# A first stage written out in a searched order, with softmax over two batches at once and its last turns mixed with the LSTM

### Which function is being tuned?

```python
x = _layernorm(x + attention(x, W, adj))         # 4 heads of 32, mask where adj == 0
h = relu(einsum('ts,bsh->bth', adj, x @ Wg0 + bg0))
h = relu(einsum('ts,bsh->bth', adj, h @ Wg1 + bg1))
for p in range(1, 5):                            # windows of p nodes
    last = lstm_last(Wih[p-1], Whh[p-1], bih[p-1], bhh[p-1], windows(h, p))
    h = h.at[:, last node of each window].set(last)
x = _layernorm(x + h)
```

### What does the change do?

The first stage has no loop any more: 16 turns are written out, each engine in a new order and with longer lags (the last graph product stands 9 turns behind the projections, not 6), and the operations of the last groups are mixed by hand-fixed lists with the first LSTM steps, up to step 5 of the first pair. A table says which PSUM bank each product takes and whose reader it waits for. The maximum, the shift and the sum of the softmax take two batches in one instruction; the shifted scores go to `pr`, where the exponential is taken in place, and `sc` is gone. Waits that other waits cover are left out. The split projections begin with group 1, not 3. All copies of `y2` are ScalarE's and all residual sums GpSimd's, and the constants not needed at once come over ScalarE's queue. The arithmetic is otherwise the same.

```diff
@@ -29,8 +28,19 @@
...
-USES = ("h2", "y1", "q", "k", "v", "t0", "t1", "t2", "t3", "h1", "ot", "pv", "y2")
-LAGS = {"q": 0, "k": 0, "v": 0, "t0": 2, "t1": 2, "t2": 2, "t3": 2, "pv": 2, "ot": 3, "y1": 5, "h1": 5, "y2": 5, "h2": 6}
+LOOP_USES = (("ot", 4), ("h1", 7), ("pv", 3), ("y1", 6), ("v", 0), ("t0", 2), ("t1", 2),
+             ("t3", 2), ("y2", 8), ("t2", 2), ("k", 0), ("q", 0), ("h2", 9))
...
+TURNS = 16
+XR_LAG = 3
+FIRST_SPLIT = 1
...
-            sc = s1("sc", [D, 2, GW])
...
-            mx = s1("mx", [D, GB, HEADS])
+            mx = s1("mx", [D, 2, HEADS, 2])
...
-                def body(it, j):
-                    def turn(use):
-
-                        g, m = lagged(it, j, LAGS[use])
-                        bank_free(pe, it, use)
-                        return g, m, bank(m, use)
-
-                    fixed = isinstance(it, int)
-                    if holds(it, 6):
-                        second_layer_h(*turn("h2"))
...
-                    if holds(it, 0):
-                        queries(*turn("q"))
-                        keys(*turn("k"))
-                        _, m, to = turn("v")
-                        values(m, to)
-                    if holds(it, 2):
-                        for b in range(GB):
-                            g, m, to = turn(f"t{b}")
...
-                def drain(last):
-
-                    banks = [psum[:, n, :] for n in range(8)]
-
-                    def of(back):
-
-                        return last - back, (last - back) % UNROLL
...
-                    pe.wait_ge(att_ready, last - 1)
-                    transposes_of_p(*of(0), 0, banks[6])
-                    pe.wait_ge(h1_added, last - 3)
-                    transposes_of_p(*of(0), 1, banks[5])
...
+            def empty_bank(pe, use, g):
+
+                left(pe, place_of[use, g], place_before[use, g])
+                return bank(use, g)
...
+                    need(pe, shifted[1], g)
+                    for h in range(HEADS):
+                        nc.tensor.matmul(psum[:, h, :], ident_bf[:], mask_bf[:].rearrange("p b k -> p (b k)"),
+                                         start=True, stop=False)
+                    pe.wait_ge(q_ready, g + 1)
+                    pe.wait_ge(k_ready, g + 1)
...
+                pe.wait_ge(wq_in, 16)
+                for it in range(TURNS):
+                    attention_rows(it - 4)
+                    first_layer_h(it - 7)
+                    probs_times_v(it - 3)
+                    first_layer_y(it - 6)
+                    values(it)
+                    scores(it - 1)
+                    transposes_of_p(it - 2, 0)
+                    transposes_of_p(it - 2, 1)
+                    transposes_of_p(it - 2, 3)
+                    second_layer_y(it - 8)
+                    transposes_of_p(it - 2, 2)
+                    keys(it)
+                    queries(it)
+                    second_layer_h(it - 9)
+
+                attention_rows(12)
+                probs_times_v(13)
+                first_layer_y(10)
+                second_layer_y(8)
...
+                probs_times_v(14)
+                first_layer_h(10)
+                pe.wait_ge(w1_in, 16)
+                taken_over(4)
+                one_token(1, 0, 0, "I")
+                second_layer_y(9)
+                first_layer_h(11)
+                second_layer_h(8)
...
+                taken_over(5)
+                one_token(1, 0, 0, "O")
+                one_token(0, 0, 1, "IG")
+                attention_rows(15)
+                one_token(1, 0, 1, "I")
+                one_token(0, 0, 1, "O")
+                second_layer_h(9)
+                one_token(1, 0, 1, "GO")
+                half_hi(0, 0, 0, "G")
+                first_layer_y(12)
+                half_hi(0, 0, 0, "O")
+                second_layer_h(10)
+                half_lo(0, 0, 0, "G")
+                first_layer_y(13)
...
+                def exps(g, b):
+                    if absent(g):
+                        return
+                    act.wait_ge(shifted[b // 2], g + 1)
+                    nc.scalar.activation(pr[:, g % 2, b, :], pr[:, g % 2, b, :], ACT.Exp).then_inc(exp_ready[b], 1)
...
+                for it in range(TURNS):
+                    copy_of_k(it)
+                    copy_of_q(it)
+                    normalized_x1(it - 4)
+                    exps(it - 1, 1)
+                    exps(it - 1, 0)
+                    copy_of_ot(it - 2)
+                    copy_of_y1(it - 5)
+                    store_x1(it - 4)
+                    exps(it - 1, 3)
+                    exps(it - 1, 2)
+                    relu_of_h1(it - 6)
+                    copy_of_pt(it - 1, 0)
+                    copy_of_pt(it - 1, 1)
+                    copy_of_pt(it - 1, 3)
+                    copy_of_y2(it - 7)
+                    copy_of_pt(it - 1, 2)
+                    relu_of_h2(it - 9)
...
-                def max_of(g, b):
-                    if b == 0:
-                        dve.wait_ge(score_mm, g + 1)
-                    nc.vector.tensor_reduce(mx[:, b, :], scores_of(b), AX.X, ALU.max).then_inc(max_ready, 1)
-
-                def shift(g, b):
-                    n = g * GB + b
-                    dve.wait_ge(max_ready, n + 1)
-                    need(dve, exp_ready, n - 1)
-                    nc.vector.tensor_tensor(sc[:, b % 2, :].rearrange("p (h k) -> p h k", h=HEADS), scores_of(b),
-                                            mx[:, b, :].unsqueeze(2).to_broadcast([D, HEADS, D]),
-                                            ALU.subtract).then_inc(shifted, 1)
...
-                def add_h1_bias(g, m, of):
-                    dve.wait_ge(h1_mm, g + 1)
-                    need(dve, y2_mm, g - 1)
-                    nc.vector.tensor_tensor(h1a[:, m % 2, :].rearrange("p (b t) -> p b t", b=GB),
-                                            of.rearrange("p (b t) -> p b t", b=GB),
-                                            bias0[:].unsqueeze(1).to_broadcast([D, GB, D]),
-                                            ALU.add).then_inc(h1_added, 1)
...
+                def scores_of(pair):
+
+                    return psum[:, 0:HEADS, pair * 2 * D:(pair + 1) * 2 * D].rearrange("p h (b k) -> p h b k", b=2)
+
+                def max_of(g, pair):
+                    if absent(g):
+                        return
+                    dve.wait_ge(score_mm, g + 1)
+                    nc.vector.tensor_reduce(mx[:, pair], scores_of(pair), AX.X, ALU.max).then_inc(max_ready[pair], 1)
+
+                def shift(g, pair):
+                    if absent(g):
+                        return
+                    dve.wait_ge(max_ready[pair], g + 1)
+                    nc.vector.tensor_tensor(pr[:, g % 2, 2 * pair:2 * pair + 2, :].rearrange("p b (h k) -> p h b k", h=HEADS),
+                                            scores_of(pair), mx[:, pair].unsqueeze(3).to_broadcast([D, HEADS, 2, D]),
+                                            ALU.subtract).then_inc(shifted[pair], 1)
...
+                def sums(g, pair):
+                    if absent(g):
+                        return
+                    for b in (2 * pair, 2 * pair + 1):
+                        dve.wait_ge(exp_ready[b], g + 1)
+                    nc.vector.tensor_reduce(den[:, g % 4, pair * 2 * HEADS:(pair + 1) * 2 * HEADS],
+                                            pr[:, g % 2, 2 * pair:2 * pair + 2, :].rearrange("p b (h k) -> p (b h) k", h=HEADS),
+                                            AX.X, ALU.add).then_inc(den_ready[pair], 1)
...
+                def add_h1_bias(g):
+                    if absent(g):
+                        return
+                    dve.wait_ge(h1_mm, g + 1)
...
+                for it in range(TURNS):
+                    scaled_attention(it - 4)
+                    shift(it - 2, 1)
+                    add_h1_bias(it - 7)
+                    sums(it - 3, 0)
+                    x1_statistics(it - 4)
+                    copy_of_v(it)
+                    inverse_sums(it - 3)
+                    x1_moments(it - 4)
+                    sums(it - 2, 1)
+                    max_of(it - 1, 0)
+                    max_of(it - 1, 1)
+                    shift(it - 1, 0)
+                    add_h2_bias(it - 9)
```

More of the change, by code:

```diff
@@ L186, in bank @@
[L186 to L215, removed]
@@ L217, in slot_dmas, with absent, places, take @@
-            def slot_dmas(g, m):
-                return (g - m) * 8 + 16 * (m // 2)
+            def absent(g):
+                return not 0 <= g < groups
+            def places():
+                at, before, last = {}, {}, {}
+                def take(use, g, to):
+                    at[use, g], before[use, g] = to, last.get(to)
+                    last[to] = (use, g)
+                for it in range(TURNS):
+                    for n, (use, lag) in enumerate(LOOP_USES):
+                        if not absent(it - lag):
+                            take(use, it - lag, GB + (it + n) % GB)
```

(323 more changed lines are left out.)

952 lines of the change are left out of this document (369 added, 583 removed), and 7 rows, old and new, of the table LAST_USES.

### What did one profiled run look like?

The page is one execution under the profiler, slowest core; times in us unless marked ns, Lnnn a source line. Parts: engine busy times, 40 slices in busy tenths (PEclk is TensorE's granted clock), DMA queues, the critical chain, the costliest instruction groups (busy, mean ns, idle before and its releaser), DMA issues.

```text
span 496.9 us, 10729 instructions
## 1 busy us (share of the span) xinstructions
PE 459.7 (93%) x3629; PEld 382.2 (77%) x3644; DVE 413.2 (83%) x1014; ACT 377.8 (76%) x764; POOL 121.6 (24%) x167
## 2 busy tenths in 40 slices
PE   6788999999999988977999999999999999999971
PEld 3566887888888776636899778998779987799961
DVE  2989999999999996554787898887998879988874
ACT  1466788888888887863777788878898777987764
POOL 1654544444444233110000133000230001320004
PEclk9899999999999999997999999999999999999995
DMA  5502321121111111100000001000101001010012
GB/s 154 170 23 66 106 66 65 65 65 65 63 63 63 44 44 65 42 1 0 2 0 2 1 1 42 2 2 1 42 3 42 1 2 42 2 44 1 2 43 84
DMA packets 10702, 19.81 MB, mean 40 GB/s; under 512 B 1568, under 2 KB 2464, under 8 KB 10656
## 3 DMA queue, kind: packets, MB, share of 16 engines
q1 hardware_dynamic: 8352, 15.03, 9.2%
q10 hardware_dynamic: 2304, 4.20, 2.2%
HBM read 10.83 MB, written 4.19 MB: 30 GB/s over the span
## 4 chain that ended last, share of the span: by engine, by line
PE 71%; ACT 11%; DVE 11%; issue 5%; DMA 1%; POOL 0%; ACTq 0%; DVEq 0%; SPq 0%; POOLq 0%
PE psum L1016 24%; PE psum L1018 17%; PE psum L1027 6%; PE psum L289 3%; DVE sc L640 3%; PE psum L349 3%; PE psum L356 3%; PE psum L307 3%; ACT pr L467 3%; PE psum L333 2%; ACT pt L473 2%; PE psum L283 2%; PE psum L325 2%; ACT h1a L497 2%; DVE mx L634 1%
## 5 line engine op out<-in xcount | busy, mean ns | idle before, releaser
L929 ACT ACTIVATE k_or_gates<-psum,b_lstm 128x256 f32<-128x256 f32 (+2 forms) x312 | 159.1, 562 | 37.3 <-PE psum L1018 24.4
L1016 PE MATMUL psum<-h_split,w_hi 128*128 128x256 f32 (+2 forms) x576 | 148.7, 320 | 1.9 <-DVE h_split L982 1.8
L1016 PEld LDWEIGHTS psum<-h_split,w_hi 128*128 128x128 f32 x576 | 102.8, 190 | 11.1 <-DVE h_split L982 2.3
L1018 PE MATMUL psum<-h_step_split,w_hi 128*128 128x256 f32 (+2 forms) x384 | 102.1, 328 | 4.7 <-DVE h_step_split L982 4.5
L1016 PE MATMUL psum<-h_split,w_lo 128*128 128x256 f32 (+2 forms) x288 | 87.6, 308 | 0.0
L1018 PEld LDWEIGHTS psum<-h_step_split,w_hi 128*128 128x128 f32 x384 | 67.2, 190 | 11.9 <-DVE h_step_split L982 5.9
L937 ACT ACTIVATE tanh_c<-cell 128x512 f32<-128x512 f32 (+2 forms) x88 | 45.0, 511 | 22.6 <-DVE cell L956 12.7
L1018 PE MATMUL psum<-h_step_split,w_lo 128*128 128x256 f32 (+2 forms) x192 | 59.5, 314 | 0.0
L1016 PEld LDWEIGHTS psum<-h_split,w_lo 128*128 128x128 f32 x288 | 54.9, 191 | 3.6 <-issue 2.4
L1587 POOL TENSOR_TENSOR h_split<-h_all,h_split 128x512 fp32r<-128x512 f32 x8 | 12.1, 1510 | 171.0 <-DVE h_split L982 171.0
L467 ACT ACTIVATE pr<-sc 128x512 f32<-128x512 f32 x64 | 38.8, 640 | 18.2 <-DVE sc L640 18.2
(11 more groups left out here) (92 smaller groups left out, 839.4 us busy)
## 6 DMA issues: line engine op xcount, KB each, us to landing
xt<-x_cols SPq DMA_DIRECT2D x16, 256.0 KB, 2.9
xr<-x_rows SPq DMA_DIRECT2D x16, 256.0 KB, 2.8
x_rows<-x ACTq DMA_DIRECT2D x16, 256.0 KB, 3.2
out<-out_sb SPq DMA_DIRECT2D x7, 512.0 KB, 2.6
w_raw<-w_ih SPq DMA_DIRECT2D x3, 256.0 KB, 3.4
w_raw<-w_hh SPq DMA_DIRECT2D x3, 256.0 KB, 3.8
out<-out_sb SPq DMA_DIRECT2D x2, 256.0 KB, 2.0
w_in<-w_ih SPq DMA_DIRECT2D x1, 256.0 KB, 4.4
```

The lines of the kernel that those rows point to most:

```text
L929: nc.scalar.activation(gates[c][:, GATE[gate], 0:n], psum[:, BANK[c][GATE[gate]], 0:n], ACT.Tanh if gate == "G" else ACT.Sigmoid, bias=b_l ...
L1016: return nc.tensor.matmul(shaped(bank, slot)[:, batches], weights, h_view(h_split[c][:, x_part], slot)[:, batches], **flags)
L1018: return nc.tensor.matmul(bank, weights, h_step_split[c][:, x_part, 0:width(slot)], **flags)
```

### How fast was the old version?

| | before |
|---|---|
| median of 3 runs | 500.43 us (500.39 to 500.54) |
| the profiled execution | 498.54 us, span 496.9 us |
| PE busy | 459.7 us (93%) |
| DVE busy | 413.2 us (83%) |
| ACT busy | 377.8 us (76%) |
| POOL busy | 121.6 us (24%) |
| share of PE in the chain that ended last | 71% |
| share of ACT, of DVE in it | 11%, 11% |

### Did it help?

Run time went down by 4.0%.

The changed kernel takes 479.33 us (median of 4 runs, 478.24 to 479.52) against 500.41 us for the kernel before in the same comparison (median of 4 runs). The ratio is 0.9595, with a 95% interval from 0.9579 to 0.9610 (the two medians by themselves give 0.958): 4.0% faster. The profiled execution took 478.24 us, its span is 476.3 us; before it was 496.9 us, so the two profiles lie 20.6 us apart.

A forecast was written before the change was run, and what follows sets the result against it. TensorE was taken to bound the kernel, the change paying as far as it closes PE's gaps. Gains of 1.5 + 2 + 1.4 + 7 = 11.9 us, less 1.5 us for new waits, gave 490 us, range 482 to 499.

The forecast's parts named there:

- that term: Hand-over from first stage to LSTM: mixing LSTM steps of both chains into the last groups wins back 7 us of 12.
- pool of 12 us: Hand-over, 176.9 to 240 us: 9.2 us of idle PE plus about 3 us for a granted clock of 0.95.
- The share won: Hand-over: mixing should win back 7 of 12 us, since independent work stands beside every wait.
- The clock: Hand-over, 176.9 to 240 us: granted clock 0.95 against 1.00, worth about 3 us.
- Steady turns: Some ten first-stage turns of 11.70 us: PE has only 0.2 us a turn to give back, about 1.5 us.
- the merged softmax: VectorE in the first stage: six merged pairs save 0.5 us a turn at most, off the path in steady turns.
- The filling: First 59 us, PE idle for 11.7 us: shorter softmax and constants loaded earlier may win 2 us.
- the earlier constants: First 59 us, some 5 us of PE's idle time being the first load: with VectorE's shorter softmax may win 2 us.
- Split projections: Groups 1 and 2: 1.39 us in place of two plain products at 1.05 us each, 1.4 us saved together.
- The tax for new waits: Whole kernel: 1.5 us taken off the 11.9 us of gains for new waits in fixed orders.
- The way to the slow side: In-order waits for late results, 0.5 us a turn over 16 turns, hand-over half won: 503 us; slower overall had chance 0.09.
- the 0.09 us: VectorE softmax sums: the most a merged pair saves, from 0.68 us for one alone against 0.59 us for each further.

### Why was the prediction wrong?

The measured 479.3 us lie below the range. The mechanism was named: TensorE bounds the kernel, its gaps at the hand-over from the first stage to the LSTM are the largest, and mixing fills them. The step that failed is the size of that term. It was put at 7 us out of a pool of 12 us; the runs give about 15 us. With 14.9 us in place of 7 us the same sum gives 482.1 us, and without the 1.5 us taken off for new waits 480.6 us.

- **Main cause of the outcome.** LSTM steps of both chains stand between the dependent operations of the last groups. With that mixing alone taken back the kernel takes 498.2 us, as slow as the kernel before (ratio 1.0006 against 0.9595). With only steps 2 to 5 taken back it takes 493.1 us. So mixing the steps 2 to 5 is worth 14.5 us and mixing the one-token steps 0 and 1 another 5 us.
- **The pool was too small.** It was 9.2 us of idle PE between 176.9 and 240 us plus 3 us for the clock. That counts a matmul as busy from start to end, with short waits between overlapping ones hidden. The start-to-start time of each kind of matmul where nothing disturbs it shows them: by it the kernel before takes 65.7 us (175.8 to 241.5) for 50 us of work there, 15.7 us too many, and the changed one 50.8 us. The weight loads hinted at it: 39.3 us in 63.1 us, 62%, against 86% in the LSTM stage behind. The Trainium skill, page "Perfetto Trace Analysis", section "Identifying the Most-Contended Engine", says that the busy share of matmuls is not a good measure of how close a kernel is to the roofline, because matmuls are pipelined, and names the busy share of the weight loads as one to use. The trace agrees: PE's busy share there was 85%, where start-to-start times give 76% (50 of 65.7 us), and after the change the weight loads rose to 77% (35.9 of 46.9 us from 176 us on) in the same kind of mixture. The page's reason is that pipelined instructions look smaller in the trace; here the error went the other way, the busy time being larger than the work.
- **The share won was too small as well, and this was the larger error.** The forecast let the fixed lists win 7 of the 12 us. They leave next to nothing: PE is busy for all of the 46.9 us from 176 us on, and 14.9 of the 15.7 us are won.
- **The clock was taken for more than it is.** 3 us of the pool were its. With eight products whose result nobody reads put into two waits of the kernel before, its two half-clock stretches at the hand-over go, and it gains 0.7 us, an estimated 1.5 us if the fillers' delay is added back. At half clock PE was partly just slower at reaching the next wait: in the first stretch, 3.4 us long, it is idle for 0.8 us once the clock is full.
- **Steady turns: 1.5 us forecast, 2.2 us measured.** The turn fell from 11.70 to 11.33 us, below the 11.50 us of PE's busy time, for the same reason: the second layer's first product counted as 1.13 us of busy time, and in the changed kernel the next product starts 0.89 us after it. That the merged softmax is off this path was right: with one batch per instruction again the turn is still 11.33 us. Its size was right too: put at up to 0.5 us of VectorE a turn, it measures 0.37 to 0.48 us.
- **The filling: 2 us forecast, 1 to 2 us measured,** and partly by luck. No gain of the earlier constants shows: PE's first product starts at 4.92 us instead of 4.00 us and the first group's scores at 13.35 us instead of 10.54 us, for the first load lands later and the values of group 1 now stand ahead of them too. The profiled execution of the changed kernel has no half-clock stretch in the filling, where the kernel before has one of 3.4 us. With one batch per softmax instruction the steady turns begin 2.9 us later; some 1.4 us of that are the longer softmax, the rest a half-clock stretch.
- **Split projections: 1.4 us forecast, about 0.6 us possible.** The plain product was priced at 1.05 us, from a row that is 0.2 us longer than the product needs. Undisturbed it takes 0.86 us, so two cost 1.72 us against 1.39 us, 0.33 us a group.
- **The tax for new waits, 1.5 us, did not come.** The chain that ended last is PE for 90% of the span. The way to the slow side, an engine waiting in order in every turn, did not come either, the turn being 11.33 us; its 503 us were also added up wrong, for 8 us of waits against 1.5 + 2 + 1.4 + 3.5 us of gains give 500 us.

### What carries over to other kernels?

Where a pipelined stage drains into one whose first steps form a dependent chain, interleave the two on every engine's list: each alone leaves its own waits bare, and here the mixing as a whole was worth 20 us, 14.5 us of them by the steps 2 to 5, which the kernel before did not mix, while filling and steady turns gave 3 to 4 us together. Price such a stretch by the start-to-start time of each kind of matmul against its undisturbed one, not by the busy share alone. An engine off the path, like VectorE with one batch per instruction, can be nearly always busy and still cost nothing in the steady turns while it costs in the filling.

### What did the runs show of the hardware?

The granted clock fell to 0.50, 1.2 GHz, in the kernel before at 223.2 and at 230.0 us, after waits of 1.8 and 2.6 us with little work around them; with fillers in these waits it stayed at 1.00, which is 2.4 GHz. The changed kernel with the LSTM steps of its first pair all behind the first stage had the longer idle time in sum, 13.6 us in 67 us, and kept a clock of 1.00 there in its profile, so the sum of the gaps alone does not tell when the clock falls.

In the filling every kernel but the changed one had a half-clock stretch of 3.4 us. PE's wait for the second group's softmax, in the changed kernel, in the one with one batch per softmax instruction, and in the one with only the steps 0 and 1 mixed:

```profile
19.55 1.04 PE L457 MATMUL psum<-mask_bf,ident_bf 128*128 128x512 bf16 x4 [2.55 <-DVE pr L1237]
```

```profile
19.87 1.04 PE L457 MATMUL psum<-mask_bf,ident_bf 128*128 128x512 bf16 x4 [2.86 <-DVE pr L1240]
```

```profile
19.00 1.17 PE L457 MATMUL psum<-mask_bf,ident_bf 128*128 128x512 bf16 x4 [2.91 <-DVE pr L1237]
```

After the wait of 2.55 us the clock stayed at 1.00; after those of 2.86 and 2.91 us it fell to 0.50, at 21.2 and 19.8 us. The first and the third have the same code up to there, so the clock can fall in one execution and stay in another of the same instructions. In the second of these kernels the 32 score products behind the wait took 1.72 us instead of the changed kernel's 1.10 us.

A merged VectorE instruction saves a little each time. The maxima of a group, and then its shifts (two merged ones in the changed kernel, then four single ones):

```profile
14.97 2.26 DVE mx L1231 x2
17.23 2.27 DVE pr L1237 x2
```

```profile
15.03 2.39 DVE mx L1232 x4
17.42 2.40 DVE pr L1240 x4
```

Each row saves 0.13 us, 0.065 us a pair. That is below the 0.09 us which the prediction took as the bound, and it agrees with the 0.37 to 0.48 us that six pairs save in a steady turn. Where TensorE bounds, this buys nothing; in the filling, where PE waits for VectorE, it shortens the wait.
